# The last routing moved into the fourth visit of a conditioned mixture-of-experts kernel, with its copies shared by two engines

### What does this kernel compute?

```python
y = einsum('bct,bcd->bdt', x, W[condition])        # per item: 64x64 weight on 64x1024
xf = y.reshape(-1, 1024)                           # 8192 rows
scores = xf @ Wr.T                                 # 64 experts
top_vals, top_idx = top_k(scores, 16)
G = zeros(N, 64).at[rows, top_idx].set(softmax(top_vals))
h = einsum('nd,krd->nkr', xf, A)                   # rank 16: 1024 columns in all
out = x + 2.0 * einsum('nkr,kdr->nd', h * G[:, :, None], B)
```

### What does the change do?

In the seven passes after the first, the routing of the last two batches moves from the fifth visit, which goes, into the fourth. The third routing is halved: four of its eight products (one column block) run between the seventh and the eighth batch, the other four behind the eighth, ahead of the last routing. The copies of these two batches are split by item: ScalarE copies the first of the two items of each block, VectorE the second, under a semaphore of its own, `y_kept1`. VectorE's copies come behind its first combination of the pass, and the low part of the last pair follows them.

```diff
+        def kept1_at(r, gi, pair):
+            return max(0, 2 * r - 2 + max(0, BATCH[r].index((gi, pair)) - 5) if r > 0 else 0)
...
+                items = slice(0, 1) if r > 0 and k >= 6 else slice(0, BPT)
                 for i in range(2):
-                    last = nc.scalar.activation(by_item(y_block(*BATCH[r][k])[:, i, :]), conditioned(k, i), ACT.Copy)
+                    last = nc.scalar.activation(by_item(y_block(*BATCH[r][k])[:, i, :])[:, :, items, :],
+                                                conditioned(k, i)[:, :, items, :], ACT.Copy)
                 last.then_inc(y_kept, 1)
...
+            def keep(r, k):            # VectorE
+                dve.wait_ge(y_ps, STEPS8 * r + k + 1)
+                if k == 6:
+                    dve.wait_ge(y_used, 4 * r)
+                for i in range(2):
+                    last = nc.vector.tensor_copy(by_item(y_block(*BATCH[r][k])[:, i, :])[:, :, 1:2, :],
+                                                 conditioned(k, i)[:, :, 1:2, :])
+                last.then_inc(y_kept1, 1)
...
                         for half in range(2):
                             up_combine(q, S1, half)
+                            if q > 0 and half == 0:
+                                keep(q, 6)
+                                keep(q, 7)
+                                batch_lo(q, 3)
                             up_combine(q, S3, half)
                             up_combine(q, S2, half)
-                            if half == 0:
+                            if q == 0 and half == 0:
                                 batch_lo(q, 3)
...
                     pe.wait_ge(y_kept, n if k > 2 else n - 1)
+                    if r > 0 and k == 7:
+                        pe.wait_ge(y_kept1, 2 * r - 1)
...
-            def route(r, pair):
+            def route(r, pair, cs):
                 pe.wait_ge(y_kept, kept_at(r, 1, pair))
-                for i in range(2):
+                if kept1_at(r, 1, pair) > 0:
+                    pe.wait_ge(y_kept1, kept1_at(r, 1, pair))
+                for i in cs:
                     c = 2 * pair + i
...
-                last.then_inc(y_used, 1)
+                if 1 in cs:
+                    last.then_inc(y_used, 1)
...
                         elif j == 0:
                             if m == 1:
                                 condition(q, 6)
-                                route(q, 2)
+                                route(q, 2, (0,))
                                 condition(q, 7)
-                            elif m == 3:
-                                route(q, 3)
+                                route(q, 2, (1,))
+                                route(q, 3, (0, 1))
```

More of the change, by code:

```diff
@@ L147, in conditioned_moe_kernel @@
         y_kept = sem("y_kept")
+        y_kept1 = sem("y_kept1")
         y_hid = sem("y_hid")
@@ L617, in batch_hi @@
                 act.wait_ge(y_kept, kept_at(r, 0, pair))
+                if kept1_at(r, 0, pair) > 0:
+                    act.wait_ge(y_kept1, kept1_at(r, 0, pair))
                 if r > 0 and pair in (0, 2):
@@ L650, in up_hi @@
                     act.wait_ge(y_kept, kept_at(q, 1, 2 + half))
+                    if kept1_at(q, 1, 2 + half) > 0:
+                        act.wait_ge(y_kept1, kept1_at(q, 1, 2 + half))
                 else:
@@ L851, in up_combine @@
                     dve.wait_ge(y_kept, kept_at(q, 1, 2 + half))
+                    if kept1_at(q, 1, 2 + half) > 0:
+                        dve.wait_ge(y_kept1, kept1_at(q, 1, 2 + half))
                     if half == 0:
@@ L1175, in bank_free @@
                         pe.wait_ge(y_kept, STEPS8 * (q + 1))
+                        if q > 0:
+                            pe.wait_ge(y_kept1, 2 * q)
                     elif m == 2:
@@ L1249, in _ @@
                                 condition(0, 3)
-                                route(0, 0)
+                                route(0, 0, (0, 1))
                             elif m == 1:
                                 condition(0, 4)
-                                route(0, 1)
+                                route(0, 1, (0, 1))
                                 condition(0, 5)
@@ L1256, in _ @@
                                 condition(0, 6)
-                                route(0, 2)
+                                route(0, 2, (0, 1))
                                 condition(0, 7)
                             else:
-                                route(0, 3)
+                                route(0, 3, (0, 1))
                         elif j == 0:
@@ L1273, in _ @@
                                 condition(q + 1, 2)
-                                route(q + 1, 0)
+                                route(q + 1, 0, (0, 1))
                                 condition(q + 1, 3)
@@ L1277, in _ @@
                                 condition(q + 1, 4)
-                                route(q + 1, 1)
+                                route(q + 1, 1, (0, 1))
                                 condition(q + 1, 5)
```

### Where does the old version spend its time?

One profiled execution on the slowest core, in us unless ns is written; L12 is line 12 of the kernel. 1 busy time (PEld: TensorE's weight loads), 2 busy tenths in 40 slices (PEclk: granted clock), 3 DMA queues, 4 the chain that ended last, 5 costly groups with the idle time before them and its releaser, 6 DMA issues.

```text
span 1376.0 us, 25115 instructions
## 1 busy us (share of the span) xinstructions
PE 1360.7 (99%) x10056; PEld 1098.0 (80%) x10056; DVE 874.4 (64%) x1434; ACT 432.0 (31%) x641; POOL 62.9 (5%) x126
## 2 busy tenths in 40 slices
PE   6999999999999999999999999999999999999999
PEld 5787787877877878778778888888888888888887
DVE  5882744626726537356179867776677776677764
ACT  4544324333343243233344312222122221222220
POOL 1201102002001010020000000000000000000000
PEclk9999999999999999999999999999999999999999
DMA  7424443243442334432456866666666665666651
GB/s 253 124 77 165 142 130 113 83 148 110 136 148 91 110 136 148 139 117 77 147 192 240 297 235 214 238 223 213 212 218 237 226 214 208 224 226 230 220 199 62
DMA packets 164467, 238.11 MB, mean 173 GB/s; under 512 B 11646, under 2 KB 128254, under 8 KB 162814
## 3 DMA queue, kind: packets, MB, share of 16 engines
q1 hardware_dynamic: 159902, 233.41, 49.5%
q0 software_dynamic: 3840, 1.97, 0.6%
q10 hardware_dynamic: 608, 1.11, 0.2%
HBM read 156.76 MB, written 77.59 MB: 170 GB/s over the span
## 4 chain that ended last, share of the span: by engine, by line
PE 97%; DVE 1%; DMA 1%; SPq 1%; issue 0%; ACT 0%
PE chain_a L1224 25%; PE bank_a L1199 25%; PE bank_bc L1199 19%; PE chain_c L1224 13%; PE chain_b L1224 6%; PE bank_bc L1145 4%; PE bank_bc L1159 4%; DVE w_f L821 1%; DMA w_f<-in_L_ffn_A 0%; DMA x_in<-in_x 0%; DVE w_f L778 0%; DVE w L842 0%; SPq L312 0%; DVE b_turned L811 0%; SPq L307 0%
## 5 line engine op out<-in xcount | busy, mean ns | idle before, releaser
L1224 PE MATMUL chain_a<-w,op 128*128 128x512 f32 x1536 | 363.9, 389 | 0.0
L1199 PE MATMUL bank_a<-slot,w 128*128 128x512 f32 x1536 | 360.6, 392 | 0.4 <-ACT w_f L600 0.4
L1224 PEld LDWEIGHTS chain_a<-w,op 128*128 128x128 f32 x1536 | 288.3, 188 | 59.9
L1199 PEld LDWEIGHTS bank_a<-slot,w 128*128 128x128 f32 x1536 | 285.8, 188 | 61.9 <-issue 1.4
L1199 PE MATMUL bank_bc<-slot,w 128*128 128x512 f32 x1152 | 266.1, 390 | 0.0
L1199 PEld LDWEIGHTS bank_bc<-slot,w 128*128 128x128 f32 x1152 | 215.6, 188 | 51.0 <-issue 6.5
L1224 PE MATMUL chain_c<-w,op 128*128 128x512 f32 x768 | 184.5, 389 | 0.0
L1224 PEld LDWEIGHTS chain_c<-w,op 128*128 128x128 f32 x768 | 144.1, 188 | 29.9
L974 DVE TENSOR_TENSOR io<-chain_a,io 128x512 f32<-128x512 f32 x128 | 88.2, 689 | 121.2 <-PE chain_a L1224 121.2
L688 ACT ACTIVATE op<-p 128x512 fp32r<-128x512 f32 x96 | 57.1, 626 | 294.0 <-DVE p L936 231.4
L785 DVE TENSOR_TENSOR slot<-b,slot 128x1024 fp32r<-128x1024 f32 x32 | 39.2, 1224 | 171.3 <-ACT slot L620 171.3
(11 more groups left out here) (61 smaller groups left out, 865.6 us busy)
## 6 DMA issues: line engine op xcount, KB each, us to landing
p<-h_dram SPq DMA_DIRECT2D x32, 1024.0 KB, 7.9
gt<-g_dram SPq DMA_DIRECT2D x256, 128.0 KB
io<-in_x SPq DMA_DIRECT2D x32, 1024.0 KB, 5.3
out<-io SPq DMA_DIRECT2D x31, 1024.0 KB, 3.9
x_in<-in_x SPq DMA_DIRECT2D x57, 512.0 KB, 4.4
h_dram<-out_t SPq DMA_DIRECT2D x96, 256.0 KB, 2.3
h_dram<-out_u SPq DMA_DIRECT2D x8, 1024.0 KB, 5.2
b_stage<-in_L_ffn_B SPq DMA_DIRECT2D x8, 512.0 KB, 4.3
```

The source lines that it names most:

```text
L1199: last = nc.tensor.matmul(up_bank(j, m), w7[j][:, a, c, m * P:(m + 1) * P], o[:, b, c % 2, :], start=(first and c == 0 and i == 0), stop=( ...
L1224: last = nc.tensor.matmul(chain_of(q, j), o[:, a, kt, :], w[:, b, kt, :], start=(first and kt == 0 and i == 0), stop=(kt == HK - 1 and i = ...
```

### How fast was the old version?

| | |
|---|---|
| time, median of 3 runs | 1377.81 us (1377.49 to 1378.42) |
| profiled execution | 1377.72 us, span 1376.0 us |
| TensorE busy | 1360.7 us (99%) |
| VectorE busy | 874.4 us (64%) |
| ScalarE busy | 432.0 us (31%) |
| TensorE's part of the chain that ended last | 97% |
| granted clock of TensorE | 1.0 |

### Did it help?

New time over old: 1.0018, so close to no change.

| | before | after |
|---|---|---|
| median | 1377.53 us (1376.41 to 1380.28, 22 runs) | 1379.94 us (1379.44 to 1381.28, 22 runs) |
| profiled span | 1376.0 us | 1378.6 us |
| TensorE busy | 1360.7 us | 1361.0 us |
| VectorE busy | 874.4 us | 884.0 us |
| ScalarE busy | 432.0 us | 425.4 us |

The kernel became slower: ratio 1.0018, 95% interval [1.0012, 1.0024], 2.4 us. The granted clock was 1.0 in both, and busy time does not find the loss: TensorE did the same 10056 matmuls in 0.3 us more.

The account below looks back on a forecast made before the run. The prediction took TensorE to bound the stretch. Waits of 0.65 us less 0.23 us for the removed visit gave 0.42 us a pass, 2.9 us in seven: 1380.7 us, range 1378.4 to 1382.6.

Parts of the forecast that it names:

- two nearly even chances: Whole kernel: within 0.2% of the time before, chance 0.43; slower by over 0.2%, chance 0.52.
- step 2: Fifth visit removed, no matmul saved: products in one stretch save about 0.23 us a pass, 1.6 us in seven.
- Step 3: Ahead of the eighth batch: TensorE waits for copies until 411.0, half routing issued by 410.59; 0.4 us lost a pass.
- Step 4: Ahead of the last routing: the eighth batch's copies, 1.01 us plus restart, outlast the 0.86 us half routing; another 0.25 us.
- Step 1: Whole stretch: TensorE runs from stage to stage without idling, so only its own time counts.
- Step 5: VectorE's combinations and the scores come about 2 us later, still ahead of the product after next; nothing added.
- The way to the other side: Fourth visit: much shorter VectorE half copies and immediate restart remove both waits, 1376.2 us; faster by over 0.2%, chance 0.05.

### Why was the prediction right?

The prediction had the mechanism and the direction: slower, 1380.7 us with a range from 1378.4 to 1382.6, against 1379.94 us measured. The measured 2.4 us stand against a forecast of 2.9 us; the interval of the measured ratio, 1.0018 [1.0012, 1.0024], covers the bound of 0.2%. That the kernel is slower by over 0.2%, which was given the larger of two nearly even chances, is not shown: the measured ratio lies just under that bound. The two waits were forecast at 0.65 us a pass together and took 0.67 us; the forecast came out high because the removed visit gave back 0.32 us and not 0.23 us (step 2). That the waits fit so well is in part luck: added up as they stand, the prediction's own terms give 0.46 + 0.30 us (steps 3 and 4), and the sum is 0.53 us a pass, 3.7 us in seven, still inside the range.

**The main cause.** TensorE waits twice in the fourth visit of every changed pass for copies out of PSUM, 0.36 us ahead of the eighth batch and 0.31 us ahead of the last routing, because the half routing that runs meanwhile, 0.86 us, is shorter than signal, copies and restart together. The removed fifth visit gives back 0.32 us. The difference, 0.35 us in each of seven passes, is 2.45 us, and the kernel took 2.4 us longer. With the first wait taken away (the eighth batch in other PSUM banks, all else as in the change) the kernel took 1377.47 us, ratio 0.9994 [0.9985, 1.0003] to before; with both taken away (the two batches back to back in different banks and all 32 routing matmuls behind them) it took 1375.55 us, ratio 0.9982 [0.9973, 0.9991].

**Step 1: TensorE is the limit, and only its own time counts.** Right. Outside the changed stretch 48 products in a row take 10.88 us before and after, and the part of the program behind the stretch in the last pass took the same time (1376.0 - 709.01 = 666.99 us before, 1378.6 - 711.59 = 667.01 us after). These are the starts, before and after:

```profile
709.01 11.04 PE L1199 MATMUL bank_a<-slot,w 128*128 128x512 f32 x48
```

```profile
711.59 11.04 PE L1234 MATMUL bank_a<-slot,w 128*128 128x512 f32 x48
```

Single stages differ by little: in two passes of each trace the fourth batch, in the second visit, holds TensorE 0.2 to 0.4 us longer (0.73 us in all before, 0.48 us after), and the first of the changed stretches starts at 130.81 us before and at 131.23 us after. With these, 2.45 + 0.42 - 0.25 = 2.62 us stand against the 2.6 us between the two spans.

**Step 2: the removed visit is worth 0.23 us a pass.** Right for the products: 24 that stood alone took 5.67 us, and 72 together now take 5.57 + 10.88 = 16.45 us against 5.67 + 11.01 = 16.68 us. The Trainium skill, page TensorEngine Tiling (Array Packing), section Key Properties, says that a change of tiling mode drains TensorE; the 0.23 us, between 128x128 products and 64x64 visits, agree with it. What the prediction left out was the exit of the eighth batch: 1.04 us in front of products, 0.95 us in front of a routing. The sum is 0.32 us.

**Step 3: the first wait, forecast 0.40 us, took 0.36 us.** The half routing lasts 0.86 us. VectorE's two copies of 128x256 took 0.75 us (0.76 forecast), started 0.07 us after ScalarE's, right behind the combination, and TensorE started 0.15 us after they ended, as forecast, though no row stood behind that term. The terms of the forecast (the combination's end at 410.14, 0.76 us of copies, 0.15 us of restart, against 410.59 us) make 0.46 us; it wrote 410.87 for the copies' end, where its terms give 410.90, and 0.4 us for the wait. What made the wait shorter than these terms is that VectorE's first copy started 0.09 us before the recorded end of the combination (411.40 against 410.27 + 1.22 = 411.49).

**Step 4: the second wait, forecast 0.25 us, took 0.31 us.** The terms were the right ones: the delay from the batch to the copies (0.27 us from the start of the routing at 413.25 to the copies at 413.52), the copies (0.76 us) and the restart (0.14 us) make 1.17 us against a cover (the matmuls that run meanwhile) of 0.86 us. The forecast wrote "1.01 us plus restart" against 0.86 us and then 0.25 us; with the 0.15 us of its first wait its own terms give 0.30 us. With the copies left to ScalarE alone (1.09 us) the two waits grew to 0.62 and 0.54 us and the kernel took 1383.94 us; with the third routing whole ahead of the eighth batch, no cover was left for the second wait and the kernel took 1383.45 us. So the waits end with the copies, and what runs meanwhile is what hides them.

**Step 5: nothing for the later chain of VectorE.** Right. VectorE's last combination of the pass ended 12.55 us after the start of the seventh batch, against 10.83 us before (422.65 - 410.10 and 419.58 - 408.75), 1.72 us later where about 2 us were forecast, and the next products still ran at 10.88 us for 48. Its line after, and before:

```profile
421.42 1.23 DVE L889 TENSOR_TENSOR b<-s,b 128x1024 f32<-128x1024 f32 x1
```

```profile
418.35 1.23 DVE L865 TENSOR_TENSOR b<-s,b 128x1024 f32<-128x1024 f32 x1
```

**The way to the other side**, where both waits vanish and the kernel becomes faster, would have been half copies much shorter than half of a full one. They were longer: 419 ns each for 256 columns on VectorE, where 512 columns took 686 ns. The Trainium skill, page TensorEngine Tiling (Array Packing), section PSUM Bottleneck, advises using both ScalarE and VectorE to empty PSUM. The runs agree that this helps (a pass takes 22.65 us with both and 23.15 us with ScalarE alone), and show that it wasn't enough here.

### What carries over to other kernels?

When small work of a second tiling form is gathered into fewer visits, price the visit saved (here 0.32 us) against the cover it gave: work between a matmul and the reader of its copied result hides the copy, and gathering or halving that work uncovers it. Ask for each wait what runs between the last matmul and the restart, and compare it with signal, copies and restart (here 0.27 + 0.76 + 0.14 us against 0.86 us). If another PSUM bank is free at that moment, making both batches first and all their readers after keeps the saving: the kernel that does so took 1375.55 us, against 1377.9 us before.

### What did the runs show of the hardware that was not expected?

Halving a copy saves far less than half: on VectorE 128x512 from PSUM took 686 ns (another tile, in the first 60 us of the kernel before) and 128x256 took 419 ns, on ScalarE 595 and 381 ns. The groups of the changed kernel between 60 and 710 us (busy us, mean ns, idle before):

```profile
L806 DVE COPY b<-bank_bc 128x256 f32<-128x256 f32 x28 | 10.5, 419 | 9.6 <-PE bank_bc L1175 9.6
L619 ACT ACTIVATE b<-bank_bc 128x512 f32<-128x512 f32 x84 | 45.0, 595 | 90.7 <-PE bank_bc L1175 90.7
L619 ACT ACTIVATE b<-bank_bc 128x256 f32<-128x256 f32 x28 | 9.2, 381 | 14.0 <-PE bank_bc L1175 14.0
```

On a straight line through the two sizes, an estimate, that leaves 152 ns on VectorE (2 x 419 - 686) and 167 ns on ScalarE (2 x 381 - 595) that don't shrink with the columns. The Trainium skill, page VectorE: DVE Perf Modes, section on the TRN2 errata, has such a fixed part in its table of cycles; by it 128x256 from PSUM would take an estimated 392 ns on VectorE and 357 ns on ScalarE, and the measured 419 and 381 ns are each some 7% longer.

A wait of TensorE can also be absent from the idle time of its line: the 0.31 us ahead of the last routing show only as the difference of starts, since the matmuls before it are still under way. Of the 0.36 us ahead of the eighth batch the line shows 0.18 us, and of the 0.54 us ahead of the last routing with ScalarE alone 0.33 us. With ScalarE alone TensorE's last routing restarted 0.05 us after the copy's end, but the eighth batch of the same run 0.14 us, as after VectorE's copies; what makes that difference stays open.
